# A decoder layer: cross attention one head sooner, new roots in the norms, other filler and orders between heads and FFN

## What was changed

- Filler counts: 18 to 9 ahead of the first projection; 14 between the last transposes to 8 before them and 2 between.
- The first part of the second tile's values comes before two transposes; in head 0 a part of the values comes after the context.
- The cross attention's projections go to the end of head 11, energies to heads 12 and 13; GpSimd scales its rows in heads 13 and 14, VectorE did after head 15. The last head is reordered, with the cross transposes between its steps and copies shared by ScalarE and VectorE. Tokens are turned before their mean is known; the mean is taken off with the residual.
- Roots in the two later norms: ScalarE's Sqrt, then reciprocal and one Newton step on VectorE; it was an integer seed and three steps.
- Chunk 13 is decoded in heads 2 to 6 from a buffer of its own.
- The order of low parts and of scaled weights around the first FFN chunks changes.

```diff
...
-FIRST_WAIT = 18
-NORM_WAIT = 14
+FIRST_WAIT = 9
+NORM_WAIT = 8
...
+ROOT_SCALE = 2.0 ** (2.0 / 3.0)
...
-UNITS = [(0, 0), (0, 1), (0, 2), (1, 0), (1, 1), (1, 2), (2, 0), (2, 1)]
-for _chunk in range(3, NF):
+UNITS = [(0, 0), (0, 1), (0, 2), (1, 0), (1, 1)]
+for _chunk in range(2, NF):
     UNITS += [(_chunk, 0), (_chunk, 1), (_chunk - 1, 2)]
 UNITS += [(NF - 1, 2)]
 DECODED_IN_HEADS = 13
+APART = 13
 LATE_DECODED = (14, 15)
+FIRST_STEP = 2
...
+            def cross_normalise(pair):
+                pool.wait_ge(s_cinv, pair + 1)
+                for t in range(2 * pair, 2 * pair + 2):
+                    pool.tensor_scalar(xe[:, t, :], xe[:, t, :], cross_inv[:, t:t + 1], None, ALU.mult).then_inc(s_cnorm, 1)
...
-                lo_of_output_weights(s + 2)
+                if s < H - 1:
+                    lo_of_output_weights(s + 2)
                 if s // G + 2 < NG:
                     lo_of_value_weights(s // G + 2, s % G)
+                if H - 3 <= s < H - 1:
+                    cross_normalise(s - (H - 3))
+                if s == H - 2:
+                    lo_of_output_weights(H + 1)
...
+            values(0, 1, range(1))
             transpose_x(2)
             transpose_x(3)
-            values(0, 1)
+            values(0, 1, range(1, KC))
...
+                if s == 0:
+                    values(*VALUES[s], range(KC - 1))
+                    contexts(s)
+                    values(*VALUES[s], range(KC - 1, KC))
+                elif s in VALUES:
                     values(*VALUES[s])
                     contexts(s)
-                    for t in range(QT if s > 0 else 0):
+                    for t in range(QT):
                         output_tile(s - 1, t, s)
+                    if s == H - 5:
+                        cross_project(0)
+                        cross_project(1)
                 else:
-                    if s == H - 4:
-                        cross_project(0)
-                    else:
-                        cross_energies(2 * (s - (H - 3)))
+                    if s < H - 2:
+                        cross_energies(2 * (s - (H - 4)))
                     output_tile(s - 1, 0, s)
                     contexts(s)
                     output_tile(s - 1, 1, s)
-                    if s == H - 4:
-                        cross_project(1)
-                    else:
-                        cross_energies(2 * (s - (H - 3)) + 1)
-            last_head, group, head_cols = H - 1, (H - 1) // G % 2, slice((H - 1) % G * HD, ((H - 1) % G + 1) * HD)
+                    if s < H - 2:
+                        cross_energies(2 * (s - (H - 4)) + 1)
+                        last_head, group, head_cols = H - 1, (H - 1) // G % 2, slice((H - 1) % G * HD, ((H - 1) % G + 1) * HD)
             scores(last_head)
             for t in range(QT):
                 output_tile(last_head - 1, t, last_head)
             pe.wait_ge(s_ptc, 2 * last_head)
-            pe.wait_ge(s_cexp, 3)
+            cross_transpose(0)
+            pe.wait_ge(s_max, 2 * last_head + 2)
             pe.wait_ge(s_prob, 2 * last_head + 1)
-            turn(V_BANK, 0, PA)
-            turn(V_BANK, P, PA + P).then_inc(s_pt, 1)
+            turn(SB_BANK, 0, PA)
+            turn(SB_BANK, P, PA + P).then_inc(s_pt, 1)
+            cross_transpose(1)
+            pe.wait_ge(s_ptc, 2 * last_head + 1)
+            for i, kb in enumerate((0, 2)):
+                last = pe.matmul(LAST_CTX[0], v[:, group, kb, head_cols], pT[:, i * P:(i + 1) * P], start=i == 0, stop=i == 1)
+            last.then_inc(s_pv, 1)
+            cross_transpose(2)
+            output_tile(last_head, 0, H)
             pe.wait_ge(s_prob, 2 * last_head + 2)
             for i in range(TT):
                 last = turn(SA_BANK, i * P, PB + i * P)
             last.then_inc(s_pt, 1)
-            cross_transpose(0)
-            pe.wait_ge(s_ptc, 2 * last_head + 1)
-            for i, kb in enumerate((0, 2)):
-                last = pe.matmul(LAST_CTX[0], v[:, group, kb, head_cols], pT[:, i * P:(i + 1) * P], start=i == 0, stop=i == 1)
-            last.then_inc(s_pv, 1)
-            cross_transpose(1)
+            cross_transpose(3)
+            pe.wait_ge(s_ca[0], 1)
+            transpose_x(TT)
             pe.wait_ge(s_ptc, 2 * last_head + 2)
-            pe.wait_ge(s_ca, 1)
             for kb in range(TT):
                 last = pe.matmul(LAST_CTX[1], v[:, group, kb, head_cols], pT[:, 2 * P + kb * P:2 * P + (kb + 1) * P],
                                  start=kb == 0, stop=kb == TT - 1)
             last.then_inc(s_pv, 1)
-            output_tile(last_head, 0, H)
-            cross_transpose(2)
-            output_tile(last_head, 1, H + 1)
-            cross_transpose(3)
-            pe.wait_ge(s_ca, TT)
-            def mix(t, half):
+            def mix(t, half, chunks=range(KC)):
                 pe.wait_ge(s_xt_hi, TT + t + 1)
-                for c in range(KC):
+                for c in chunks:
+                    if (t, half) == (0, 0):
+                        by, count = TURNED_BY[c]
+                        pe.wait_ge(s_ca[by], count)
                     last = pe.matmul(bank[MIX_BANKS[t][half]][:, HALVES[half]], xT_cross[:, c, t * P:(t + 1) * P],
                                      turned_matrix[:, half, c, :], start=c == 0, stop=c == KC - 1)
-                last.then_inc(s_mix, 1)
-            transpose_x(TT)
-            mix(0, 0)
+                if KC - 1 in chunks:
+                    last.then_inc(s_mix, 1)
+            mix(0, 0, range(2))
+            output_tile(last_head, 1, H + 1)
+            mix(0, 0, range(2, KC))
+            mix(0, 1, range(2))
             transpose_x(TT + 1)
-            mix(0, 1)
+            mix(0, 1, range(2, KC))
             mix(1, 0)
             mix(1, 1)
+            keep_clock(NORM_WAIT, O_BANK)
             transpose_x(TT + QT)
-            keep_clock(NORM_WAIT, O_BANK)
+            keep_clock(2, O_BANK)
             transpose_x(TT + QT + 1)
             def gate_up(f):
...
             for s in range(H - 1):
-                if s > 0:
+                if s - 1 in VALUES:
                     hi_of_context(s - 1)
-                if s == H - 3:
+                if s == H - 4:
+                    cross_copy(0)
                     cross_copy(1)
-                if s == H - 2:
-                    cross_exponentials(0)
-                    cross_exponentials(1)
-                softmax(s)
-                normalise(s)
+                if s > H - 4:
+                    cross_exponentials(2 * (s - (H - 3)))
+                    cross_exponentials(2 * (s - (H - 3)) + 1)
+                for i in range(2):
+                    exponentials(s, i)
+                for i in range(2):
+                    normalise(s, i)
                 if s + 2 < H:
                     hi_of_query_key_weights(s + 2)
                 if s in VALUES:
                 if s // G + 2 < NG:
                     hi_of_value_weights(s // G + 2, s % G)
                 copy_probs(s)
-                if s == H - 4:
-                    cross_copy(0)
                 hi_of_qk(s + 1, 1)
                 hi_of_qk(s + 1, 0)
                 if s in VALUES:
                     copy_values(*VALUES[s])
                 else:
+                    hi_of_context(s)
                     hi_of_output_weights(s + 2)
+                    if s == H - 2:
+                        hi_of_output_weights(H + 1)
...
-            hi_of_context(H - 2)
-            cross_exponentials(2)
-            hi_of_output_weights(H + 1)
-            cross_exponentials(3)
-            softmax(H - 1)
-            normalise(H - 1)
-            act.wait_ge(s_pt, 2 * H - 1)
-            copy(pT[:, 0:2 * P], bank[V_BANK][:, 0:2 * P], s_ptc)
+            exponentials(H - 1, 0)
+            normalise(H - 1, 0)
+            exponentials(H - 1, 1)
+            hi_of_last_context(0)
+            normalise(H - 1, 1)
+            copy_turned(1)
             act.wait_ge(s_pt, 2 * H)
             copy(pT[:, 2 * P:6 * P], bank[SA_BANK][:, :], s_ptc)
-            copy_turned(0)
-            hi_of_last_context(0)
-            copy_turned(1)
-            hi_of_last_context(1)
-            copy_turned(2)
-            copy_turned(3)
-            for n in range(TT, TT + QT):
+            def copy_turned_x(n):
                 act.wait_ge(s_xt, n + 1)
                 copy(xT_cross[:, :, n % 2 * P:(n % 2 + 1) * P], turned_x(n), s_xt_hi)
+            copy_turned_x(TT)
+            hi_of_last_context(1)
+            act.wait_ge(s_const, 4)
+            act.activation(ln_std[:, QT:QT + 1], scaled_eps[:, :], ACT.Sqrt)
+            copy_turned_x(TT + 1)
+            def deviations(tiles, count):
+                n = slice(tiles[0], tiles[-1] + 1)
+                act.wait_ge(s_var, count)
+                act.activation(ln_std[:, n], ln_mv[:, n, 1], ACT.Sqrt, bias=scaled_eps[:, :], scale=ROOT_SCALE).then_inc(s_std, 1)
+            deviations(range(QT), 1)
+            act.wait_ge(s_x1_mean, 1)
```

(191 more changed lines are left out.)

68 lines of the change are left out of this document (38 added, 30 removed).

## What the kernel has to compute

```
x = x + attention(layernorm(x))              # 16 heads of 128, rotary, causal, softmax; Wq, Wk, Wv, Wo
query, key = ctx @ Wq2.T + bq, ctx @ Wk2.T + bk   # ctx: 512 tokens x 256; 128 wide
A = softmax(query @ key.T)                   # 512 x 512
x = x + layernorm(x) @ A.T                   # over the 512 features
gate, up = y @ Wg.T, y @ Wu.T                # y = layernorm(x); 4-bit weights x scales, 4096 wide
x = x + (gelu_tanh(gate) * up) @ Wd.T
```

## The kernel as it stood

| | |
|---|---|
| time, median of 3 runs | 367.23 us (366.58 to 382.18) |
| profiled execution: its own time | 366.53 us |
| its span on the slowest core of the page | 363.3 us (cores 363.3 to 364.0) |
| granted TensorE clock | 1.000 (core 1: 0.999) |
| TensorE busy | 351.2 us (97%) |
| VectorE busy | 314.2 us (86%) |
| ScalarE busy | 197.2 us (54%) |
| GpSimd busy | 79.2 us (22%) |
| chain that ended last | PE 86%, DVE 9%, issue 2%, ACT 2% |
| DMA | 28.03 MB, mean 77 GB/s |

### Profiler output for the unedited kernel

One profiled execution on the slowest core, in us unless ns is written; L12 is line 12 of the kernel. 1 busy time (PEld: TensorE's weight loads), 2 busy tenths in 40 slices (PEclk: granted clock), 3 DMA queues, 4 the chain that ended last, 5 costly groups with the idle time before them and its releaser, 6 DMA issues.

```text
span 363.3 us, 6054 instructions; the slowest of 8 cores (363.3 to 364.0 us)
## 1 busy us (share of the span) xinstructions
PE 351.2 (97%) x2178; PEld 310.6 (86%) x2178; DVE 314.2 (86%) x640; ACT 197.2 (54%) x346; POOL 79.2 (22%) x53
## 2 busy tenths in 40 slices
PE   8999899999999999999999798899999999999996
PEld 8988788888888888887776578899999999999995
DVE  5989889788797877878678898999999999999953
ACT  3448655766557665566676623565444444555520
POOL 0055345533355412442554000000000000000000
PEclk9999999999999999999999999999999999999999
DMA  7995554437642264321110000001011100000001
GB/s 195 296 272 115 152 135 97 103 81 137 172 131 71 53 185 110 108 81 31 51 60 0 1 2 26 33 29 31 30 44 41 35 29 31 29 31 0 2 0 58
DMA packets 13852, 28.03 MB, mean 77 GB/s; under 512 B 1664, under 2 KB 4480, under 8 KB 13824
## 3 DMA queue, kind: packets, MB, share of 16 engines
q1 hardware_dynamic: 13824, 27.66, 28.1%
HBM read 27.13 MB, written 0.52 MB: 76 GB/s over the span
## 4 chain that ended last, share of the span: by engine, by line
PE 86%; DVE 9%; issue 2%; ACT 2%; POOL 0%; DVEq 0%; POOLq 0%; ACTq 0%
PE bank L408 24%; PE bank L410 23%; PE bank L409 23%; PE bank L570 2%; PE bank L488 2%; PE bank L531 2%; PE bank L512 2%; PE bank L515 2%; PE bank L513 2%; DVE w_f L1058 1%; DVE w_lo L1064 1%; PE bank L546 1%; DVE ln_stats L898 1%; PE bank L526 1%; PE bank L536 1%
## 5 line engine op out<-in xcount | busy, mean ns | idle before, releaser
L408 PE MATMUL bank<-xT,w_hi 128*128 128x256 f32 x252 | 70.9, 281 | 0.0
L410 PE MATMUL bank<-xT,w_lo 128*128 128x256 f32 x252 | 70.9, 281 | 0.0
L409 PE MATMUL bank<-xT,w_hi 128*128 128x256 f32 x252 | 70.8, 281 | 0.0
L710 ACT ACTIVATE w_hi<-w_f 128x1024 fp32r<-128x1024 f32 x48 | 50.5, 1056 | 28.6 <-DVE w_f L1058 27.7
L374 POOL TENSOR_TENSOR wh_lo<-wqk_raw,wh_hi 128x1024 fp32r<-128x1024 f32 x15 | 36.0, 2399 | 106.8 <-ACT wh_hi L710 106.8
L1064 DVE TENSOR_TENSOR w_lo<-w_f,w_hi 128x1024 fp32r<-128x1024 f32 x45 | 53.7, 1220 | 0.3 <-ACT w_hi L710 0.3
L409 PEld LDWEIGHTS bank<-xT,w_hi 128*128 128x128 f32 x252 | 47.6, 189 | 0.5
L408 PEld LDWEIGHTS bank<-xT,w_hi 128*128 128x128 f32 x252 | 47.5, 189 | 0.5
L410 PEld LDWEIGHTS bank<-xT,w_lo 128*128 128x128 f32 x252 | 47.5, 189 | 0.0
L408 PE MATMUL bank<-xT,wh_hi 128*128 128x256 f32 (+1 forms) x132 | 44.5, 337 | 0.0
L410 PE MATMUL bank<-xT,wh_lo 128*128 128x256 f32 (+1 forms) x132 | 44.0, 333 | 0.0
(11 more groups left out here) (129 smaller groups left out, 813.2 us busy)
## 6 DMA issues: line engine op xcount, KB each, us to landing
wqk_raw<-wqk_in SPq DMA_DIRECT2D x16, 512.0 KB, 3.7
wv_raw<-wv_in SPq DMA_DIRECT2D x16, 256.0 KB, 6.9
wo_raw<-wo_in SPq DMA_DIRECT2D x16, 256.0 KB, 4.4
scales_gu<-scales_gu_in SPq DMA_DIRECT2D x16, 256.0 KB, 3.2
packed<-codes_in SPq DMA_DIRECT2D x16, 192.0 KB, 5.4
x<-x_in SPq DMA_DIRECT2D x2, 256.0 KB, 3.2
x_others<-x_in SPq DMA_DIRECT2D x2, 256.0 KB, 8.4
rope_t<-rope_in SPq DMA_DIRECT2D x1, 512.0 KB, 9.0
```

Of the source, the lines that this page charges most:

```text
L408: pe.matmul(dst, hi, rhi, start=first, stop=False)
L409: pe.matmul(dst, hi, rlo, start=False, stop=False)
L410: return pe.matmul(dst, lo, rhi, start=False, stop=last)
L710: act.activation(dst, src, ACT.Copy).then_inc(done, 1)
```

## A guess before measuring

TensorE was taken to bound both ends of the attention part, VectorE and TensorE both to be full in the FFN. Terms 1.2 + 1.7 + 3.8 - 0.5 = 6.2 us took 367.2 to 361.0 us, range 358.0 to 364.5.

## On the chip

The kernel now needs 4.0% more time.

The changed kernel took 382.05 us (median of 4 executions, 381.14 to 382.90), the kernel before 367.37 us in the same measurement: 1.0399 times as long, 95% interval 1.0376 to 1.0423. In every one of the four executions, four to six cores had a mean granted TensorE clock of 0.92; this number can't be understood without that.

The account below looks back on a forecast made before the run.

Parts of the forecast that it names:

- The strongest way that I named for a slower end: Second norm into FFN: less filler, half-rate products, and cross exponentials delaying heads 13 and 14 give 368 us; no separate chance.
- The forecast of 6.2 us gained: Whole kernel: 1.2 + 1.7 + 3.8 - 0.5 = 6.2 us, from 367.2 to 361.0.
- Start, 1.2 us from less filler: Before the first projection: nine fillers bring the first product 1.6 us sooner, VectorE takes back 0.4; gain 1.2.
- Waits for the context's low part, 1.7 us off: Heads: three waits cost 2.1 us; a values slice fills the first, hi and lo precede weights' copies; 1.7 goes.
- Last head to FFN, 3.8 us: Last head's scores to FFN: 25.7 us shrinks, with the FFN starting at 21.9; gain 3.8.
- the mixing done 13.9 us after the first score: Last head: 13.9 us, 19.5 before, as turned tiles fill softmax waits and chunk 13 is no longer decoded there.
- the rest, from mixing to FFN: After mixing: VectorE rules through mean-and-root, residuals and second norm; 8.0 us allowed, FFN starting at 21.9.
- FFN, 0.5 us more: FFN: nearly full VectorE gains gate-weight scaling (1.14) and x's low part (0.6), less a moved low part (1.14); 0.5 charged.

## Afterwards

### Why the prediction was wrong

I forecast 361.0 us; 382.05 us was measured, and 367.8 to 368.0 us in two later measurements, where the clock of 0.81 was all but absent. Two things failed, and they are separate.

**The main cause of the 382 us is TensorE's granted clock, which fell to 0.81 on four to six of the eight cores**, in the profiled core 0 from 229 us to the end of the FFN. Its span was 378.4 us, while core 2, at 1.00, ended at 363.9 us with the same program. The sum took full clock for granted. The strongest way that I named for a slower end was a fall to half clock from too little filler around the second norm, at 368 us; a clock of 0.81 held for 150 us was in none of my sums. That the later measurements came out at 368 us does not make that rival right: half clock did come, but at 40 us, behind a wait at head 1, and in none of the 24 traced cores of the changed kernel at the second norm. Only with the start as before did one to three cores run at half clock as the FFN began, and that kernel took 367.29 us.

It is not shown to be the change's doing. The same kernel, measured twice more, took 367.81 us (none of seven executions with the clock at 0.81) and 367.96 us (one of eight); of the kernel before, 4 of 50 executions had cores at 0.95 or less. Restoring the filler around the second norm gave 368.26 and 368.77 us, no better than leaving it out, and one of those twelve executions still fell (388.69 us). Cutting the old kernel's filler from 14 calls to 4, a far sharper step into the FFN, gave 368.52 us, with one of six executions at 412.19 us. Why all four executions of the first measurement fell stays open, where of the kernel before beside them one of four was long (382.18 us, its clocks not on record): the chip, the moment and the change can't be separated there. Elsewhere the change is 0.3% slower (1.0036 and 1.0026, both intervals above 1).

**The forecast of 6.2 us gained failed without the 0.81 too**: core 2, at full clock, took 0.6 us more than before (363.9 against 363.3). Term by term, on that core:

- *Start, 1.2 us from less filler.* The first product did come 1.2 us sooner (9.75 us, 10.98 before) and head 0's scores 1.0 us sooner (27.22, 28.25). It was given back within one head.
- *Waits for the context's low part, 1.7 us off.* This step had the wrong sign: of 2.15 us the three came to 2.81. One was gone, the last grew by 0.27 us, and the first doubled. In both kernels ScalarE and VectorE take head 0's values ahead of its context, each in program order. Before, TensorE made the context last, and ScalarE copied the values meanwhile. The change has TensorE end a slice of the values after the context, so all four copies came after its last product, one behind the other, with nothing left for it to do. The kernel before:

```profile
37.14 0.69 ACT L741 ACTIVATE v_hi<-bank,ln_rstd 128x512 fp32r<-128x512 f32 x1 [0.15 <-PE bank L410]
38.71 0.42 DVE L1011 TENSOR_TENSOR c_lo<-bank,c_hi 128x256 fp32r<-128x256 f32 x1
```

  The changed kernel:

```profile
37.92 0.69 ACT L787 ACTIVATE v_hi<-bank,ln_rstd 128x512 fp32r<-128x512 f32 x1 [1.30 <-PE bank L442]
38.50 0.38 ACT L756 ACTIVATE c_hi<-bank 128x256 fp32r<-128x256 f32 x1
38.64 0.75 DVE L1060 SCALAR_TENSOR_TENSOR v_lo<-bank,ln_rstd,v_hi 128x512 fp32r<-128x512 f32 x1 [1.08 <-ACT v_hi L787]
39.30 0.41 DVE L1072 TENSOR_TENSOR c_lo<-bank,c_hi 128x256 fp32r<-128x256 f32 x1
```

  TensorE waited 1.99 us where it had waited 1.02. In 10 of the 24 traced cores of the changed kernel the clock then fell to half. Core 3 of the changed kernel by stretch (length, busy PE, PEld, DVE, ACT, POOL, clock):

```profile
38.00:40.00 2.00, 0.10 (x1) 0.00 (x0) 1.14 (x3) 0.96 (x2) 0.80 (x1) 1.00 0.89 195
40.00:42.00 2.00, 1.91 (x8) 1.66 (x9) 1.85 (x6) 0.50 (x2) 0.00 (x0) 0.76 0.87 263
42.00:44.00 2.00, 2.00 (x7) 1.52 (x6) 1.39 (x6) 1.57 (x6) 0.00 (x0) 0.50 0.09 28
44.00:46.00 2.00, 2.00 (x11) 1.68 (x10) 0.24 (x1) 2.00 (x4) 0.49 (x1) 0.89 0.01 4
```

  Over the 14 executions of the unedited kernel's two later measurements in which no core fell to 0.81, 64 of 112 core spans have a mean clock of about 0.995 and a median near 365.9 us, the other 48 near 364.4 us. Each of the 14 has at least one such core, and the slowest core is the time. With 18 calls of filler at the start and head 0 in its old order, both undone together, the kernel took 367.29 us, ratio 1.0003: between them these two edits account for the 0.3%.
- *Last head to FFN, 3.8 us.* The direction held, the size was 1.5 us (25.69 to 24.16). The step that failed is the mixing done 13.9 us after the first score: it took 18.1 us (198.40 to 216.51), though the rest, from mixing to FFN, took 6.05 us where I had allowed 8.0. TensorE alone was busy for 16.6 of those 18.1 us, as it was for 16.8 of 19.4 in the kernel before, so my stepping left out 2.7 us or more of TensorE's own work, whatever the others did (columns as in the stretches above). The kernel before:

```profile
197.27:216.70 19.43, 16.79 (x92) 13.50 (x92) 16.59 (x53) 9.68 (x21) 3.11 (x2) 1.00 0.00 1
```

  The changed kernel:

```profile
198.40:216.51 18.11, 16.59 (x94) 13.84 (x95) 9.69 (x28) 9.29 (x20) 7.55 (x5) 1.00 0.01 1
```

  The other 1.5 us were waits, nearly all of it one wait for GpSimd, whose scaling I had charged nothing. One tile of 128x512 took it 1.56 to 2.09 us, where VectorE took 0.48, and its last pair stood behind another piece of work (columns: start, us):

```profile
198.01 1.28 POOL L396 TENSOR_TENSOR wh_lo<-wo_raw,wh_hi 128x512 fp32r<-128x512 f32 x1 [2.73 <-ACT wh_hi L756]
199.27 3.10 POOL L417 TENSOR_SCALAR xe<-xe,cross_inv 128x512 f32<-128x512 f32 x2
...
202.52 0.63 PE L602 MATMUL bank<-ident,xe 128*128 128x128 f32 x4 [1.44 <-POOL xe L417]
```

  TensorE's first cross transpose waited for it until 202.52 us. The turn of the last probabilities stands behind that transpose, VectorE waited 2.90 us for the turn, and the reciprocal for the other half of the softmax came behind that, at 203.75 us. No run put the scaling back on VectorE, so what it cost in the end is not shown. The Trainium skill (GPSIMD Engine Reference, Engine selection) calls one-input work on GpSimd roughly line-rate; this trace has it over three times as long as on VectorE, and the measurement decides.
- *FFN, 0.5 us more.* Mis-sized: 1.0 us more (140.3 to 141.3). A chunk is 8.45 us of TensorE and, with a decoding step, mostly 8.70 us of VectorE, so VectorE's low part of the gated product slips back for ten chunks. Ahead of its second down product the kernel before had that part 1.7 us early (242.37 against 244.07), the changed one 0.4 us (243.06 against 243.44), as the scaling of chunk 1's gate weights had moved in. With the FFN's decoding left out (and the start undone in the changed kernel), full-clock cores got 2.1 us faster in the changed kernel and 0.5 us in the old one.

That test also bears on where the gain went: without that decoding the changed kernel, with its old start, ended 1.3 us ahead of the old one (362.0 against 363.3 us), with it 0.3 us behind (364.1 against 363.8 us). The last head's gain was real, and the FFN's VectorE queue took it. On top of it came half clock: with the decoding left out, executions in which a core dipped as the FFN began took about 365.8 us, and the one without such a core 363.96. About 0.04 us a head in heads 1 to 10 (11.29 against 11.25) went missing as well, and I have not traced it.

### What to carry to other kernels

Before a verdict on a change is believed, look at the granted clock of every core, and run the unedited kernel again beside the experiments: without that control, restored filler would have passed for the cure of a 14 us loss. Before a stage is forecast to shrink, add up what its busiest engine has to do there: 13.9 us could not hold 16.6 us of TensorE's work, and the trace of before shows that. When TensorE's work is moved behind another product, follow its copy too: if it keeps its place in its engine's program, the copy that TensorE needs next now waits behind it. And where two engines are both full, ask what each has in hand at every hand-over: work moved from the wait ahead of a stage into the stage is only free while that slack lasts.

### What the runs showed of the hardware that I had not expected

- The clock has a level of 0.81 that can fall on a pair of cores (0 and 1, 4 and 5 in the traced execution) while the other pair of the die keeps 1.00. It stretched the spacing of 256-column products from 0.119 to 0.133 us, 1.12 times, less than 1 / 0.81.
- One wait of 1.99 us on TensorE, after 27 us of dense work, was followed by half clock for some 4 us in 20 of 40 traced cores (with the filler around the second norm as changed or restored), though the wait was the same in all. In 16 traced cores with 1.02 us there, and in 16 with 1.35 to 1.37 us, none fell.
- Some 7 us of half clock at the start of the FFN cost 1.4 us in the kernel with the start undone (median spans 365.5 against 364.1 us), and 2.0 us once the FFN's decoding was left out as well (364.0 against 362.0): part of the loss had been hidden, as VectorE's queue held the core back anyway.
- The time less the slowest core's span was 1.7 to 1.9 us in all executions of the changed kernel and its variants, and 2.2 to 3.3 us in those of the kernel before, so a slowest core 1.6 us longer (366.0 against 364.4 us) showed as only 1.0 to 1.3 us. No run here tells why.
